# ScalarE's layer-0 step of a two-layer graph network: two neighbouring pieces change places

## The chip, the cores and the metric

The kernel runs on one core of one Trainium2 chip. The metric is the device time of one execution in microseconds. The engines are named as in the profile: PE is TensorE's matmul side and PEld its weight loads, DVE is VectorE, ACT is ScalarE, POOL is GpSimd and SP is SyncE; SPq and POOLq are their DMA queues.

## What is computed

Two edge-convolution layers on 50000 nodes of 128 features, with 25000 edges sorted by destination, and a residual at the end. Cut to what matters:

```python
h = jnp.maximum(_layernorm(x, axis=-1), 0.0)
# for each layer:
x_i = h[dst]; x_j = h[src]
m = _leaky(jnp.concatenate([x_i, x_j - x_i], axis=-1) @ W1 + b1) @ W2 + b2
h = _leaky(_layer_norm(segment_sum(m, dst, num_segments=50000), g, b))
# at the end:
x = x + h
```

## The kernel before

The edges are cut into 196 tiles of 128, and four tiles make a group, so there are 49 groups of 512 edges. The nodes are cut into 98 windows of 512 rows. For each engine the order of the work is written out by hand as a loop over steps, and semaphores join the loops; each engine executes its own list strictly as written. Layer 0 has 59 steps. In step `s` the engines work on different groups at once. With `g1 = s-1`, `n = s-5`, `r = s-6` and `u = s-10`, ACT goes through these pieces in a full step:

1. `e_n` (L602, four instructions): normalise the gathered destination rows of group `g1`.
2. `e_m` (L608), `e_hT` (L612), `e_yT` (L616), `e_hT` again (L619): copies out of PSUM for several groups.
3. `n_root` (L625): the square roots for the layer norms of this step. DVE needs them for `n_inv` (L739) and `n_shift` (L741), and raises `shift_made` after `n_shift`.
4. `take_nodes(w)` (L582): the first window of placed nodes is copied from the PSUM tile `b_p` to `w_out`. PE has filled `b_p` in `place(0, w)` (L808) by multiplying one-hot rows with the finished rows; the second `place` of the step waits for this copy, through `nodes_made`.
5. `e_yn` (L633, four instructions): normalise the finished rows of group `n`, with the scale and shift that `shift_made` announces. PE turns them in L881.
6. `e_zs` (L639): the sloped copy of the first matmul, after `z_summed`. DVE's `e_hidT` (L755) needs it.
7. `e_rows` (L594 and L643): rows of group `r` on their way to DRAM. They come out of the PSUM tile `b_f`, into which L881 writes next, so L881 waits for L643 through `rows_made`.
8. `e_v` (L647, L648): the scaled copies of what L881 turned.
9. `take_nodes` (L582) for the step's second window.

Placed nodes exist from step 10 on, finished rows in steps 5 to 53, and a new group `g1` up to step 49. So steps 10 to 49 hold pieces 4, 5 and 6 together, which is 40 full steps, and steps 50 to 53 are four draining steps with pieces 4 and 5 but no new group.

POOL fetches the rows of each group with eight indirect DMAs (L543 for destinations, L550 for sources) into one of four slots. It may start on group `g` once group `g-4` has been normalised by ACT (`i_normed`) and DVE (`normed`). DVE opens a step with `n_stats` (L709) on the newest group, which has to have landed, and `n_var` (L727) lets ACT's `n_root` go. After layer 0, POOL waits until every window has been stored before it gathers for layer 1, because layer 1 reads what layer 0 wrote. Layer 1 has a loop of its own, which the change does not touch.

Of the kernel before, what the change touches and what calls it, by code (L numbers as in the profile page):

```python
# [30 lines left out]
def build(nc, x, src, dst, weights, out):  # L31
# [30 lines left out]
    with ExitStack() as ctx:  # L62
# [194 lines left out]
        def flat(bank):  # L257
            return bank[:, :, :].rearrange("p a b -> p (a b)")
# [161 lines left out]
        def active(g):  # L420
            return 0 <= g < GROUPS

        def uses(g, ring):

            return g // ring + 1

        def need(eng, semaphore, count):
            if count > 0:
                eng.wait_ge(semaphore, count)
# [28 lines left out]
        def windows(u):  # L458

            return range(2 * u, 2 * u + 2) if active(u) else ()  # L460
# [107 lines left out]
        def columns(s):  # L568

            lo = 0 if active(s - 5) else 4  # L570
            hi = 12 if active(s) else 4
            return lo, hi
# [3 lines left out]
        def scalar_fast(act):  # L576

            def take_nodes(w):
                act.wait_ge(placed[0], w + 1)
                if w >= RO:  # L580
                    act.wait_ge(stored[0][w % RO], 16 * uses(w - RO, RO))
                nc.scalar.activation(w_out[:, w % RO, :, :], b_p[:, :, :], ACT.Copy).then_inc(nodes_made, 1)  # L582

            def raise_nodes(w):
                act.wait_ge(placed[1], w + 1)
                act.wait_ge(nodes_made, NODE_GROUPS + max(w - 1, 0))
                nc.scalar.activation(e_v[:, w % 2, :], flat(b_p), ACT.Copy).then_inc(nodes_sloped, 1)  # L587

            def mark_last(l, r):
                if r >= RP:  # L590
                    act.wait_ge(rows_out[l][r % RP], 16 * uses(r - RP, RP))
                elif l == 1:
                    act.wait_ge(rows_out[0][r], 16 * len(range(r, GROUPS, RP)))
                return nc.scalar.activation(e_rows[:, r % RP, :, D], last_cols[:, r * K:(r + 1) * K], ACT.Copy)  # L594

            for s in range(STEPS[0]):
                g1, g2, t, n, r, u = s - 1, s - 2, s - 4, s - 5, s - R0, s - R0 - 4
                if active(g1):
                    act.wait_ge(shift_made, norms.index(g1) + 1)
                    need(act, hi_turned, g1)  # L600
                    for k in range(K):
                        last = nc.scalar.activation(e_n[:, 0, k, :], e_x[:, g1 % RX, 0, k, :], ACT.Identity,  # L602
                                                    bias=n_shift[:, 4 + k:5 + k], scale=n_inv[:, 4 + k:5 + k])
                    last.then_inc(i_normed, 1)
                if active(g2):
                    act.wait_ge(m_summed, g2 + 1)
                    need(act, y_summed[0], g2 - RM + 1)
                    nc.scalar.activation(e_m[:, g2 % RM, :, :], b_m[:, :, :], ACT.Copy).then_inc(m_made, 1)  # L608
                if active(g1):
                    act.wait_ge(hj_turned, g1 + 1)  # L610
                    need(act, z_summed[0], g1)
                    nc.scalar.activation(e_hT[:, 1, :], flat(b_h), ACT.Relu).then_inc(hj_copied, 1)  # L612
                if active(t):
                    act.wait_ge(y_summed[0], t + 1)
                    need(act, y_turned, t)
                    nc.scalar.activation(e_yT[:, :], flat(b_y[t % 2]), ACT.Copy).then_inc(yT_copied[0], 1)  # L616
                if active(g1):
                    act.wait_ge(hi_turned, g1 + 1)
                    nc.scalar.activation(e_hT[:, 0, :], flat(b_h), ACT.Relu).then_inc(hi_copied, 1)  # L619
                if s in norms:  # L620
                    lo, hi = columns(s)
                    c = norms.index(s)
                    act.wait_ge(vars_made, c + 1)
                    need(act, inv_made[0], c)
                    nc.scalar.activation(n_root[:, lo:hi], n_var[:, lo:hi], ACT.Sqrt, bias=eps_col[:, 0:1],  # L625
                                         scale=1.0 / D).then_inc(rooted[0], 1)
                for w in windows(u)[0:1]:
                    take_nodes(w)
                if active(n):
                    act.wait_ge(shift_made, norms.index(s) + 1)  # L630
                    need(act, n_turned, n)
                    for k in range(K):
                        last = nc.scalar.activation(e_yn[:, k, :], b_e[:, k, :], ACT.Identity, bias=n_shift[:, k:k + 1],  # L633
                                                    scale=n_inv[:, k:k + 1])
                    last.then_inc(y_normed, 1)
                if active(g1):
                    act.wait_ge(z_summed[0], g1 + 1)
                    need(act, hid_made[0], g1)
                    nc.scalar.activation(e_zs[:, :], flat(b_z), ACT.Identity, bias=slope_b1[:, 0:1], scale=SLOPE).then_inc(z_sloped, 1)  # L639
                if active(r):  # L640
                    mark_last(0, r)
                    act.wait_ge(rows_summed, r + 1)
                    nc.scalar.activation(e_rows[:, r % RP, :, 0:D], b_f[:, :, :], ACT.Copy).then_inc(rows_made[0], 1)  # L643
                if active(n):
                    act.wait_ge(n_turned, n + 1)
                    need(act, leaked, n)
                    nc.scalar.activation(e_v[:, 0, :], flat(b_f), ACT.Identity, bias=high_b[:, 0:1], scale=vec_col[:, 2:3])  # L647
                    nc.scalar.activation(e_v[:, 1, :], flat(b_f), ACT.Identity, bias=low_b[:, 0:1],  # L648
                                         scale=slope_g[:, 0:1]).then_inc(scaled, 1)
                for w in windows(u)[1:2]:  # L650
                    take_nodes(w)

            for s in range(STEPS[1]):
                t, y, n, u = s - 2, s - 3, s - R1, s - R1 - 4
                for w in windows(u)[0:1]:
                    raise_nodes(w)
                if active(y):
                    act.wait_ge(m_finished, y + 1)
                    need(act, inv_made[1], y - 1)
                    if y == 0:  # L660
                        act.wait_ge(n_turned, GROUPS)
                    for k in range(K):
                        last = nc.scalar.activation(e_yn[:, k, :], b_e[:, k, :], ACT.Square, accum_out=q_sum[:, y % 2, k:k + 1])  # L663
                    last.then_inc(squared, 1)
                if active(t):
                    act.wait_ge(y_summed[1], t + 1)
                    need(act, m_finished, t)
                    if t == 0:
                        act.wait_ge(y_turned, GROUPS)
                    nc.scalar.activation(e_yT[:, :], flat(b_y[t % 2]), ACT.Copy).then_inc(yT_copied[1], 1)  # L670
                if active(y):
                    act.wait_ge(squared, y + 1)
                    nc.scalar.activation(q_root[:, y % 2, :], q_sum[:, y % 2, :], ACT.Sqrt, bias=eps_col[:, 0:1],
                                         scale=1.0 / D).then_inc(rooted[1], 1)
                    mark_last(1, y).then_inc(last_set, 1)
                for w in windows(u)[1:2]:
                    raise_nodes(w)
# [327 lines left out]
        @block.scalar  # L1005
        def _(act):
            act.wait_ge(flag_made, 1)
            ok = act.value_load(flag[0:1, 0:1], min_val=0, max_val=1)
            with act.If(ok == 1):
                scalar_fast(act)  # L1010
            with act.Else():
                scalar_general(act)
# [177 lines left out]
```

## Time and profile before

| | us |
|---|---|
| device time, median of 3 runs | 1180.38 |
| lowest and highest of the 3 | 1174.31 and 1181.69 |
| the profiled execution's own time | 1183.49 |
| its span in the trace | 1181.6 |
| ACT busy in the span | 594.4 (50%) |
| PE busy in the span | 935.1 (79%) |
| DVE busy in the span | 830.4 (70%) |
| POOL busy in the span | 738.2 (62%) |

The shares are means over a preparation of some 65 us, layer 0 up to 630 us and layer 1 after it, and these have different limits. ACT's 50% hides that it is busy for most of layer 0 and for little of layer 1. The profiled execution took about 3 us more than the median of the three runs, so a sum made in the trace is carried over to the median as a difference.

### The profile page before, as it was taken

Reading aid. Unit: us, or ns where it says so; the run is one execution under the profiler, and the core shown is the slowest. Engines: PE = TensorE matmul, PEld = TensorE weight load, DVE = VectorE, ACT = ScalarE, POOL = GpSimd, SP = SyncE. Lnnn points to the kernel's source line nnn. Section 1 sums busy time; section 2 is a strip of 40 time slices with the busy share of each in tenths; the row PEclk is TensorE's granted clock in tenths of the full one; section 3 lists DMA queues with packets and bytes.
Section 4 is the critical chain, followed back from the end, with each engine's and each line's share of the span. In section 5 each row is a group of like instructions: output and inputs, shape, how many; then the busy total and the mean of one; then the engine's idle time right before and its main releaser. Section 6 shows DMA issues by size and latency. Waiting matters only on the chain.

```text
span 1181.6 us, 21897 instructions
## 1 busy us (share of the span) xinstructions
PE 935.1 (79%) x5790; PEld 768.6 (65%) x5790; DVE 830.4 (70%) x2283; ACT 594.4 (50%) x1623; POOL 738.2 (62%) x705
## 2 busy tenths in 40 slices
PE   1248799998999898999755998989888798888862
PEld 1126677776777677777654786768667676776752
DVE  6857788887887787786521487777668777778643
ACT  0047888887888788788710232323222233232320
POOL 4757777777777777771005765766766667666334
PEclk9999999999999999899956688786878778787855
DMA  1223678877887778676554489999899898989775
GB/s 38 54 86 88 143 188 212 209 202 197 205 201 206 183 205 207 171 209 157 150 147 122 127 182 221 235 229 226 201 233 222 219 221 224 230 221 236 206 209 164
DMA packets 342941, 218.23 MB, mean 185 GB/s; under 512 B 30967, under 2 KB 320864, under 8 KB 342816
## 3 DMA queue, kind: packets, MB, share of 16 engines
q1 hardware_dynamic: 324000, 178.24, 59.6%
q0 software_dynamic: 18816, 38.57, 13.3%
q8 instruction: 48, 0.79, 0.3%
q14 instruction: 77, 0.63, 0.2%
HBM read 139.25 MB, written 77.41 MB: 183 GB/s over the span
## 4 chain that ended last, share of the span: by engine, by line
POOL 25%; SPq 25%; issue 16%; PE 13%; DMA 13%; ACT 5%; DVE 2%; POOLq 0%; DVEq 0%; ACTq 0%
POOL e_x L550 13%; SPq L498 13%; POOL e_x L543 10%; DMA b_rows<-e_rows 6%; SPq L495 3%; PE psum L808 3%; DMA out<-w_out 3%; SPq L434 2%; PE psum L816 2%; ACT e_n L602 2%; POOL w_out L566 2%; DMA e_x<-in_x,src_cols 2%; PE psum L911 1%; SPq L448 1%; SPq L497 1%
## 5 line engine op out<-in xcount | busy, mean ns | idle before, releaser
L550 POOL DMA_INDIRECT e_x<-h_rows,src_cols x196 | 208.0, 1061 | 148.2 <-DMA h_rows<-w_out 94.1
L808 PE MATMUL psum<-w_win,w_oh 113*128 113x128 f32 x1568 | 248.8, 309 | 42.8 <-ACT w_out L582 18.8
L808 PEld LDWEIGHTS psum<-w_win,w_oh 113*128 113x128 f32 x1568 | 227.0, 222 | 51.0 <-issue 27.7
L543 POOL DMA_INDIRECT e_x<-in_x,dst_idx x196 | 191.5, 977 | 80.7 <-issue 58.0
L550 POOL DMA_INDIRECT e_x<-in_x,src_cols x196 | 199.4, 1017 | 59.8 <-issue 58.9
L816 PE MATMUL psum<-e_same,e_m 128*128 128x136 f32 (+2 forms) x1168 | 198.2, 320 | 0.0
L816 PEld LDWEIGHTS psum<-e_same,e_m 128*128 128x128 f32 x1168 | 175.2, 226 | 26.8 <-issue 25.9
L587 ACT ACTIVATE e_v<-psum 128x512 f32<-128x512 f32 x98 | 58.6, 598 | 238.0 <-PE psum L808 124.1
L686 DVE TENSOR_SCALAR w_rel<-w_win,group_neg 112x4 f32<-112x4 f32 x196 | 55.7, 284 | 137.7 <-DMA w_win<-b_rows 136.9
L689 DVE TENSOR_TENSOR w_oh<-node_iota,w_rel 112x512 f32<-112x512 f32 x196 | 142.8, 729 | 6.8
L663 ACT ACTIVATE e_yn<-psum 128x128 f32<-128x128 f32 x196 | 51.6, 278 | 132.7 <-PE psum L911 132.7
L566 POOL TENSOR_TENSOR w_out<-e_n,e_x 128x512 f32<-128x512 f32 x50 | 69.6, 1392 | 77.2 <-DMA out<-w_out 63.9
L911 PE MATMUL psum<-w2c,e_yT 128*128 128x128 f32 x392 | 116.5, 387 | 0.0
L709 DVE BATCH_NORM_STATS2 n_stats<-e_x 128x6 f32<-128x128 f32 x392 | 80.4, 278 | 44.6 <-DMA e_x<-in_x,src_cols 43.6
L566 POOL TENSOR_TENSOR w_out<-e_hT,e_x 128x512 f32<-128x512 f32 x48 | 66.5, 1385 | 68.9 <-DMA out<-w_out 65.7
L908 PE MATMUL psum<-bias_rows,e_count 3*128 3x128 bf16 x196 | 47.3, 241 | 55.8 <-DMA e_count<-counts 45.2
L697 DVE TENSOR_TENSOR e_same<-e_line,dst_cols 128x576 f32<-128x576 f32 x98 | 89.5, 913 | 0.0
L911 PEld LDWEIGHTS psum<-w2c,e_yT 128*128 128x128 f32 x392 | 71.9, 229 | 16.4
L602 ACT ACTIVATE e_n<-e_x,n_shift,n_inv 128x128 f32<-128x128 f32 x196 | 80.5, 490 | 0.5 <-DVE n_shift L741 0.5
L582 ACT ACTIVATE w_out<-psum 128x512 f32<-128x512 f32 x98 | 58.3, 595 | 36.4 <-PE psum L808 17.7
L633 ACT ACTIVATE e_yn<-psum,n_shift,n_inv 128x128 f32<-128x128 f32 x196 | 73.6, 462 | 5.0 <-DVE n_shift L741 5.0
L898 PE MATMUL psum<-w1d,e_h1T 128*128 128x128 f32 x392 | 65.6, 323 | 13.0 <-DVE e_hidT L785 13.0
(149 smaller groups left out, 1603.7 us busy)
## 6 DMA issues: line engine op xcount, KB each, us to landing
w_win<-b_rows SPq DMA_DIRECT2D x784, 56.4 KB
e_line<-dst_lines SPq DMA_DIRECT2D x98, 288.0 KB, 5.4
b_rows<-e_rows SPq DMA_DIRECT2D x98, 258.0 KB, 3.9
h_rows<-w_out SPq DMA_DIRECT2D x98, 256.0 KB
e_x<-in_x SPq DMA_DIRECT2D x97, 256.0 KB, 6.3
out<-w_out SPq DMA_DIRECT2D x97, 256.0 KB, 5.3
e_x<-in_x,dst_idx POOLq DMA_INDIRECT x196
e_x<-in_x,src_cols POOLq DMA_INDIRECT x196
```

What stands on the lines that cost most here:

```text
L498: sp.dma_start(w_win[0:W, w % RW, j, :], b_dram[bass.ds(at, W), :]).then_inc(win_in[l][w % RW], 16)
L543: pool.indirect_dma_start(e_x[:, slot, 0, k, :], None, table, bass.IndirectOffsetOnAxis(dst_idx[:, g * K + k:g * K + k + 1], 0)).then_inc( ...
L550: pool.indirect_dma_start(e_x[:, slot, 1, k, :], None, table, bass.IndirectOffsetOnAxis(src_cols[:, g * K + k:g * K + k + 1], 0)).then_inc ...
L566: pool.tensor_tensor(w_out[:, w % RO, :, :], t_ring[w % RT], e_x[:, w % RX, 0, :, :], ALU.add).then_inc(nodes_raised, 1)
L602: last = nc.scalar.activation(e_n[:, 0, k, :], e_x[:, g1 % RX, 0, k, :], ACT.Identity, bias=n_shift[:, 4 + k:5 + k], scale=n_inv[:, 4 + k: ...
L633: last = nc.scalar.activation(e_yn[:, k, :], b_e[:, k, :], ACT.Identity, bias=n_shift[:, k:k + 1], scale=n_inv[:, k:k + 1])
L689: nc.vector.tensor_tensor(w_oh[0:W, w % RH, :, :], node_iota[0:W, :, :], w_rel[0:W, w % RW, :].unsqueeze(2).to_broadcast([W, K, P]), ALU.i ...
L697: nc.vector.tensor_tensor(e_same[:, m % RM, :, :], e_line[:, m % RB, :, :], dst_cols[:, m * K:(m + 1) * K].unsqueeze(2).to_broadcast([P, K ...
L709: of_x = nc.vector.bn_stats(n_stats[:, 4 + 4 * c + k, :], e_x[:, s % RX, c, k, :])
L808: last = nc.tensor.matmul(b_p[:, j, :], w_oh[0:W + 1, w % RH, j, :], w_win[0:W + 1, w % RW, j, 0:D], start=True, stop=True)
L816: return nc.tensor.matmul(flat(b_y[bank % 2])[:, at:at + hi - lo], e_m[:, g % RM, k, :], e_same[:, g % RM, k, lo:hi], start=False, stop=stop)
L911: last = nc.tensor.matmul(b_e[:, k, :], e_yT[:, k * P:k * P + P], w2c[:, :], start=False, stop=True)
```

## The change

In each step of layer 0, ACT now does piece 5 (`e_yn`) ahead of piece 4 (the first `take_nodes`). Nothing is added or removed, and no semaphore changes. The lists of PE, DVE, POOL and SP are the same instruction for instruction.

```diff
@@ -624,8 +624,6 @@
                     need(act, inv_made[0], c)
                     nc.scalar.activation(n_root[:, lo:hi], n_var[:, lo:hi], ACT.Sqrt, bias=eps_col[:, 0:1],
                                          scale=1.0 / D).then_inc(rooted[0], 1)
-                for w in windows(u)[0:1]:
-                    take_nodes(w)
                 if active(n):
                     act.wait_ge(shift_made, norms.index(s) + 1)
                     need(act, n_turned, n)
@@ -633,6 +631,8 @@
                         last = nc.scalar.activation(e_yn[:, k, :], b_e[:, k, :], ACT.Identity, bias=n_shift[:, k:k + 1],
                                                     scale=n_inv[:, k:k + 1])
                     last.then_inc(y_normed, 1)
+                for w in windows(u)[0:1]:
+                    take_nodes(w)
                 if active(g1):
                     act.wait_ge(z_summed[0], g1 + 1)
                     need(act, hid_made[0], g1)
```

On ACT, in the middle of layer 0, one full step from `n_root` on reads like this before, with the semaphores that each instruction waits for (`psum7` is `b_p`, `psum5` is `b_e`):

```order
L625 ACTIVATE n_root<-n_var,eps_col 128x12 [waits inv_made0,vars_made]
L582 ACTIVATE w_out<-psum7 128x512 [waits stored0_0,placed0]
L633 ACTIVATE e_yn<-psum5,n_shift,n_inv 128x128 [waits n_turned,shift_made]
L633 ACTIVATE e_yn<-psum5,n_shift,n_inv 128x128 x3
L639 ACTIVATE e_zs<-psum1,slope_b1 128x512 [waits hid_made0,z_summed0]
L594 ACTIVATE e_rows<-last_cols 128x4 [waits rows_out0_1]
L643 ACTIVATE e_rows<-psum6 128x4x128 [waits rows_summed]
```

The same place in the changed kernel, where L633 is now L631:

```order
L625 ACTIVATE n_root<-n_var,eps_col 128x12 [waits inv_made0,vars_made]
L631 ACTIVATE e_yn<-psum5,n_shift,n_inv 128x128 [waits n_turned,shift_made]
L631 ACTIVATE e_yn<-psum5,n_shift,n_inv 128x128 x3
L582 ACTIVATE w_out<-psum7 128x512 [waits stored0_0,placed0]
L639 ACTIVATE e_zs<-psum1,slope_b1 128x512 [waits hid_made0,z_summed0]
L594 ACTIVATE e_rows<-last_cols 128x4 [waits rows_out0_1]
L643 ACTIVATE e_rows<-psum6 128x4x128 [waits rows_summed]
```

The copy of the placed nodes has moved behind four instructions that wait for DVE's shift. On ACT again, in a draining step, before:

```order
L625 ACTIVATE n_root<-n_var,eps_col 128x4 [waits inv_made0,vars_made]
L582 ACTIVATE w_out<-psum7 128x512 [waits stored0_2,placed0]
L633 ACTIVATE e_yn<-psum5,n_shift,n_inv 128x128 [waits n_turned,shift_made]
L633 ACTIVATE e_yn<-psum5,n_shift,n_inv 128x128 x3
L594 ACTIVATE e_rows<-last_cols 128x4 [waits rows_out0_2]
```

and in the changed kernel:

```order
L625 ACTIVATE n_root<-n_var,eps_col 128x4 [waits inv_made0,vars_made]
L631 ACTIVATE e_yn<-psum5,n_shift,n_inv 128x128 [waits n_turned,shift_made]
L631 ACTIVATE e_yn<-psum5,n_shift,n_inv 128x128 x3
L582 ACTIVATE w_out<-psum7 128x512 [waits stored0_2,placed0]
L594 ACTIVATE e_rows<-last_cols 128x4 [waits rows_out0_2]
```

Here too the copy has moved behind `e_yn`, with no `e_zs` after it.

## Rows read from the trace of the kernel before

**Rows 1.** Busy time per engine in two stretches, before and after the first placed nodes

```profile
core 0: us, PE busy (x) PEld busy (x) DVE busy (x) ACT busy (x) POOL busy (x), PEclk, DMA share, GB/s
116.09:144.64 28.55, 22.92 (x149) 17.34 (x148) 20.33 (x76) 23.65 (x55) 21.84 (x22) 1.00 0.62 144
144.64:276.55 131.91, 120.33 (x850) 99.64 (x848) 106.81 (x387) 115.89 (x262) 100.19 (x104) 1.00 0.80 202
```

**Rows 2.** What POOL waited for between 55 and 560 us (total, times, longest)

```profile
POOL e_x L543 <- ACT e_n L602: 7.3, 2, 7.0
```

**Rows 3.** Timeline of POOL, first gather of groups 11 and 48 (in time order)

```profile
142.24 1.25 POOL L543 DMA_INDIRECT e_x<-in_x,dst_idx  x1 [0.30 <-issue]
...
525.73 0.95 POOL L543 DMA_INDIRECT e_x<-in_x,dst_idx  x1 [0.30 <-issue]
```

**Rows 4.** Timeline of ACT, one undisturbed full step

```profile
303.83 0.29 ACT L625 ACTIVATE n_root<-n_var,eps_col 128x12 f32<-128x12 f32 x1
304.23 0.60 ACT L582 ACTIVATE w_out<-psum 128x512 f32<-128x512 f32 x1
304.73 1.50 ACT L633 ACTIVATE e_yn<-psum,n_shift,n_inv 128x128 f32<-128x128 f32 x4
306.10 0.71 ACT L639 ACTIVATE e_zs<-psum,slope_b 128x512 f32<-128x512 f32 x1
...
306.84 0.60 ACT L643 ACTIVATE e_rows<-psum 128x512 f32<-128x512 f32 x1
308.25 0.78 ACT L647 ACTIVATE e_v<-psum,high_b,vec_col 128x512 f32<-128x512 f32 x1 [0.81 <-PE psum L881]
```

**Rows 5.** Timeline of ACT, a step before any placed nodes exist

```profile
129.51 0.29 ACT L625 ACTIVATE n_root<-n_var,eps_col 128x12 f32<-128x12 f32 x1
130.31 1.51 ACT L633 ACTIVATE e_yn<-psum,n_shift,n_inv 128x128 f32<-128x128 f32 x4 [0.50 <-DVE n_shift L741]
131.70 0.69 ACT L639 ACTIVATE e_zs<-psum,slope_b 128x512 f32<-128x512 f32 x1
```

**Rows 6.** What ACT waited for between 60 and 560 us, `e_yn` alone

```profile
ACT e_yn L633 <- DVE n_shift L741: 5.0, 8, 0.8
```

**Rows 7.** Timeline of PE in the step of rows 4

```profile
306.64 1.06 PE L808 MATMUL psum<-w_win,w_oh 113*128 113x128 f32 x8
307.58 0.63 PE L881 MATMUL psum<-ident,e_yn 128*128 128x128 f32 x4
```

**Rows 8.** As rows 1, ACT alone, cut at starts of `e_n` (four a step)

```profile
276.55:289.77 13.22, 1.64 (x4) 1.00 0.64 165
289.77:391.27 101.50, 16.43 (x40) 1.00 0.81 205
391.27:404.87 13.60, 1.64 (x4) 1.00 0.64 167
465.75:478.67 12.92, 1.64 (x4) 0.96 0.69 178
478.67:491.09 12.42, 1.64 (x4) 0.77 0.68 173
```

**Rows 9.** Timeline of DVE, then ACT, where gathers landed late

```profile
279.59 1.65 DVE L709 BATCH_NORM_STATS2 n_stats<-e_x 128x6 f32<-128x128 f32 x8 [4.74 <-DMA e_x<-in_x,src_cols]
...
282.87 0.30 ACT L625 ACTIVATE n_root<-n_var,eps_col 128x12 f32<-128x12 f32 x1 [2.30 <-DVE n_var L727]
...
471.77 0.30 ACT L625 ACTIVATE n_root<-n_var,eps_col 128x12 f32<-128x12 f32 x1 [2.00 <-DVE n_var L727]
```

**Rows 10.** Timeline of ACT, then PE, in the first draining step

```profile
564.44 0.60 ACT L582 ACTIVATE w_out<-psum 128x512 f32<-128x512 f32 x1 [1.04 <-PE psum L808]
...
565.18 1.13 PE L808 MATMUL psum<-w_win,w_oh 113*128 113x128 f32 x8
567.15 0.63 PE L881 MATMUL psum<-ident,e_yn 128*128 128x128 f32 x4 [0.85 <-ACT e_rows L643]
```

**Rows 11.** Timeline of POOL between the layers

```profile
629.70 0.94 POOL L550 DMA_INDIRECT e_x<-h_rows,src_cols  x1 [94.13 <-DMA h_rows<-w_out]
```

## The prediction

> **What bounds the kernel now.** I first cut layer 0 into stretches by engine, then followed ACT's own list through one step, and last asked what the other engines wait for.
>
> From the first placed nodes on, ACT is busy 115.89 of 131.91 us and PE 120.33 [rows 1]. That stretch holds 13 steps of 10.15 us, and the ten between two disturbances take 10.15 us each as well (101.50 / 10, [rows 8]). So steady a period is that of a closed loop, and ACT's step shows which one. There is no idle time before the copy to `w_out`, `e_yn`, `e_zs` or L643. The wait of 0.81 us before `e_v` is for L881 on PE [rows 4], and L881 in turn starts at 307.58, just after ACT's L643 ended at 307.44 [rows 4, 7]. ACT waits only for answers to what it has itself just done, so whatever is added ahead of L643 lengthens the step.
>
> POOL is a second bound, very near. From 55 us on it waited for ACT's `e_n` twice, 7.3 us in all, 7.0 of it at once [rows 2], and then issued gathers without a pause: groups 11 to 48 take it (525.73 - 142.24) / 37 = 10.36 us each [rows 3], a little more than ACT's 10.15. So the gathers slip against ACT until one lands too late. Three steps show it. They last 13.22, 13.60 and 12.92 us [rows 8]; in the first, DVE sat idle 4.74 us for the gather and ACT 2.30 us for DVE [rows 9]. They cost 3.07 + 3.45 + 2.77 = 9.29 us over 10.15. After the third, the clock granted to PE fell (0.77 on average, so partly 1.2 GHz in place of 2.4), and that step took 12.42 us, 2.27 more.
>
> **The swap in a full step.** A step without placed nodes shows what lies behind `n_root` when nothing fills it: `e_yn` starts 130.31 - 129.51 = 0.80 us later, 0.50 of that idle for DVE's shift, and `e_zs` 1.39 us after `e_yn` [rows 5]. In a full step the copy starts 0.40 us after `n_root`, `e_yn` 0.50 after the copy, and `e_zs` 1.37 after that: 306.10 - 303.83 = 2.27 us in all [rows 4]. The copy is nearly free now, because it stands where ACT would wait. In the new order it is 0.80 to `e_yn`, 1.39 to the copy and 0.50 to `e_zs`, together 2.69 us. **Each of the 40 full steps gets 0.42 us more ahead of `e_zs`.** The bounds are 0.12 (if `e_yn` could start 0.50 us after `n_root`, though no row has it sooner than 0.80) and 0.50 (the whole wait is new). I take 0.42, since the same two DVE instructions stand between.
>
> Is it hidden further on? Behind the copy `e_zs`, L643, L881, `e_v` and the next step's `e_n` each follow directly on the one before, so all move by 0.42. PE's second `place` waits for the copy. It starts at 306.64 now, and L881 0.94 us later [rows 7]. The copy would start 2.19 us after `n_root`, at 306.02, and end at 306.62. The place then starts some 0.1 us later and would let L881 go at 307.7, but L643, moved by 0.42, lets it go only at 308.0. So no second delay comes on top, and nothing is hidden either: 40 x 0.42 = **+16.8 us**.
>
> **What the longer step gives back.** POOL's list is untouched and it waits for no slot, so its gathers land when they did. At the first late gather ACT waited 2.30 us with `n_root` [rows 9]. By then 13 full steps have moved ACT by 13 x 0.42 = 5.5 us, so the gather is 3 us early and the 3.07 us vanish. By the second, ACT has moved by 24 x 0.42 - 3.07 = 7.0 us, against a lateness of 2.7 (13.60 - 10.15, less the 0.77 us that a late step loses after its wait, 3.07 - 2.30). By the third it has moved by 31 x 0.42 - 6.52 = 6.5 us, against the 2.00 of [rows 9]. All three are absorbed: **-9.3 us**. A step of 10.57 us is above POOL's 10.36, so no new lateness has a cause.
>
> **The clock.** It fell once, after the third late step; the two others left it at 1.00 [rows 8]. With the late step gone I take the 2.27 us as gone too: **-2.3 us**. The Trainium skill ("TensorE: Matmul & The Clock Gate", section "Why this matters for your kernels") asks for no long idle gaps between bursts of matmuls, since the clock drops after one. By that rule the drop goes with the gap, and the sum is mine. The trace agrees in one gap of three; were the drop to have another cause and stay, the sum would be 2.3 us higher.
>
> **The draining steps.** There ACT waits 1.04 us for the place before it copies, from 563.40 on [rows 10], where `n_root` (0.3 us) ended; so `n_root` started near 563.1. Swapped, `e_yn` no longer stands behind that wait, but the copy starts 2.19 us after `n_root`, at 565.3 instead of 564.44. The second place follows a copy's start by 0.74 us and lasts 1.13 [rows 10], so it ends near 567.2, and L881, now at 567.15, follows it: +0.1 us. In the other three steps I allow up to 0.4 each way and take **+0.4 us** for all four, between -1.5 and +1.5. POOL, which waits 94.13 us until all is stored and starts at 629.70 [rows 11], and layer 1 behind it simply move.
>
> **Sum:** 16.8 - 9.3 - 2.3 + 0.4 = +5.6 us. The profiled execution took 1183.49 us and would take 1189.1. The median of the three runs is 3.1 us lower, and I apply the difference to it: 1180.4 + 5.6 = **1186.0 us**. The three runs spread over 7.4 us; about 1% is what a measurement of this kernel can tell from no change.
>
> **Rivals.**
>
> *The late gathers stay.* If a late landing comes from what the DMA queues do at that point of the program, and not from POOL's slipping, it moves along with the steps and nothing is given back: 16.8 + 0.4 = +17.2, or 1197.6 us, 1.5% slower. For it speaks that each landing came late all at once, by over 4 us, where ten steps before the second had not one microsecond of it [rows 8]. Against it, 3 to 5 us of slack are new at each of the three places, which absorbs a fresh delay too. It passes 1% once 6 us of the 11.6 are kept, that is, two of the three late steps.
>
> *POOL alone is the bound.* If layer 0 runs at the pace of the gathers, only what is above 10.36 us counts: 40 x 0.21 = 8.4 us, and the drain may give 1.5 back: +7, 1187.3 us. This is nearly the forecast by another road.
>
> *Faster.* If the shift comes early, so that a step gains 0.12 us only, while the late steps and the clock's fall vanish and the drain gives its best, it is 40 x 0.12 - 11.6 - 1.5 = -8 us, 1172. Against it: ACT waited for the shift eight times between 60 and 560 us, 5.0 us in all [rows 6], and the ordinary case is the 0.50 of [rows 5].
>
> *PE's clock falls in the longer step.* PE is busy 91% of a full step now and would be 87%. A partly halved step costs 2.27 us [rows 8]; in a third of the 40 that is +30 us, 1213 with the rest. Against it: in the three steps before 144.64 PE was busy only 80% (22.92 of 28.55) and the clock was 1.00 [rows 1].
>
> That the swap does nothing is excluded in the full steps, since ACT executes its list as written.
>
> **How the numbers follow.** The forecast and POOL alone, its near relative, get 0.68 together; the late gathers staying, wholly or for the most part, 0.24; faster 0.05; the clock 0.03. The first group lies within 1%. Faster by over 1% is the far end of that rival, 0.03. Slower by over 1%, above +11.8 us, takes the clock and most of the second case, 0.25. The range runs from 1179 (the forecast less the drain's best end and the runs' scatter) to 1199 (the full 17.2 with the drain's worst end).
>
> **What the changed profile would show.** A wait of about 0.5 us for `n_shift` before `e_yn` in every full step, over 20 us in total where it was 5.0; `e_zs` 2.69 us after `n_root`; a step of 10.57 us; DVE waiting less for gathers and more for `n_root`; no step of 13 us, and the clock at 1.00 up to the drain; POOL's first gather of layer 1 near 635 us. If that one starts near 647, the second case holds. If the wait before `e_yn` is there but the step still takes 10.15 us, my reading of ACT as a closed loop is wrong.

## The result, and the profile after

The changed kernel took 1184.47 us, median of 20 runs (1179.66 to 1192.16), beside 1180.36 us for the kernel before, median of 20 (1171.07 to 1187.14). The ratio is 1.0043, 95% interval 1.0025 to 1.0061, so it is slower by 5.1 us, between 3.0 and 7.2 (the medians themselves lie 4.1 us apart). The forecast was 5.6 us more, and 1186.0 us for the median. Its profiled execution took 1185.82 us.

The page of the changed kernel, its first two lines of busy time:

```profile
span 1184.0 us, 21897 instructions
...
PE 937.1 (79%) x5790; PEld 763.8 (65%) x5790; DVE 827.3 (70%) x2283; ACT 591.6 (50%) x1623; POOL 741.3 (63%) x705
```

The span is 2.4 us longer, and nothing moves on this page that would say why. Layer 0 has to be cut at starts of `e_n`. All comparisons below use the same 39 steps, from the `e_n` of step 10 to that of step 49. First this stretch before and after, ACT's `e_n` alone (us, busy, PEclk, DMA share, GB/s):

```profile
144.64:551.97 407.33, 64.08 (x156) 0.99 0.78 198
```

```profile
146.83:555.76 408.93, 64.07 (x157) 1.00 0.79 197
304.11:314.59 10.48, 1.64 (x4) 1.00 0.81 200
```

39 steps take 1.60 us more than before. They are all alike, 10.48 like the one shown: 39 x 10.485 is 408.9. The three steps of 12.92 to 13.60 and the one of 12.42 us of [rows 8] have no counterpart.

One full step on ACT, timeline of the changed kernel, beside [rows 4]:

```profile
308.02 0.30 ACT L625 ACTIVATE n_root<-n_var,eps_col 128x12 f32<-128x12 f32 x1
308.82 1.50 ACT L631 ACTIVATE e_yn<-psum,n_shift,n_inv 128x128 f32<-128x128 f32 x4 [0.50 <-DVE n_shift L741]
310.20 0.61 ACT L582 ACTIVATE w_out<-psum 128x512 f32<-128x512 f32 x1
310.68 0.71 ACT L639 ACTIVATE e_zs<-psum,slope_b 128x512 f32<-128x512 f32 x1
...
311.34 0.63 ACT L643 ACTIVATE e_rows<-psum 128x512 f32<-128x512 f32 x1
```

`e_yn` starts 0.80 us after `n_root` with an idle 0.50 for the shift, and `e_zs` 2.66 us after `n_root` where it was 2.27. L643 starts 3.32 us after `n_root`, which was 3.01. So 0.39 us arrive at `e_zs`, 0.31 at L643, and 10.485 - 10.15 = 0.335 in the step. L643 copies what PE's L873 wrote. The timeline of PE, first L873 in the step of [rows 4] in the kernel before, then the step of the changed kernel:

```profile
305.75 1.05 PE L873 MATMUL psum<-w,e_h1T 128*128 128x128 f32 x8
```

```profile
309.94 1.05 PE L873 MATMUL psum<-w,e_h1T 128*128 128x128 f32 x8
310.95 1.13 PE L808 MATMUL psum<-w_win,w_oh 113*128 113x128 f32 x8
312.11 0.63 PE L881 MATMUL psum<-ident,e_yn 128*128 128x128 f32 x4
```

Before, L643 started at 306.84, 0.04 us after L873's end; now it starts at 311.34, 0.35 us after it. The second `place` starts 0.75 us after its copy, and by the 0.94 us of [rows 7] it would let L881 go at 311.89. L643 ends at 311.97 and L881 starts 0.14 us behind that, at 312.11, as far behind as before.

What ACT waited for between 60 and 560 us after the change (total, times, longest), the row for `e_yn`:

```profile
ACT e_yn L631 <- DVE n_shift L741: 22.0, 44, 0.5
```

What DVE waited for there, the row for gathers, first before and then after:

```profile
DVE n_stats L709 <- DMA e_x<-in_x,src_cols: 43.6, 29, 5.3
```

```profile
DVE n_stats L709 <- DMA e_x<-in_x,src_cols: 0.4, 2, 0.2
```

In this execution DVE never waited over 0.2 us for a gather. Its wait for `n_root` ahead of `n_inv` went from 46.0 to 91.5 us, as the prediction said. The first draining step, timeline of ACT and then of PE, beside [rows 10]:

```profile
567.14 0.32 ACT L625 ACTIVATE n_root<-n_var,eps_col 128x4 f32<-128x4 f32 x1
568.02 1.51 ACT L631 ACTIVATE e_yn<-psum,n_shift,n_inv 128x128 f32<-128x128 f32 x4 [0.56 <-DVE n_shift L741]
569.40 0.61 ACT L582 ACTIVATE w_out<-psum 128x512 f32<-128x512 f32 x1
```

```profile
570.16 1.13 PE L808 MATMUL psum<-w_win,w_oh 113*128 113x128 f32 x8 [0.80 <-ACT w_out L582]
571.12 0.60 PE L881 MATMUL psum<-ident,e_yn 128*128 128x128 f32 x4
```

The copy starts 2.26 us after `n_root` and L881 3.98 us after it; before, `n_root` started at 563.07 and L881 came 4.08 us after it. POOL's first gather of layer 1, beside [rows 11]:

```profile
633.27 0.94 POOL L550 DMA_INDIRECT e_x<-h_rows,src_cols  x1 [92.29 <-DMA h_rows<-w_out]
```

It is 3.57 us later than before: 2.19 were there already at the stretch's start (146.83 against 144.64, ahead of every full step), 1.60 are the stretch, and -0.22 the rest. Layer 1 then took 1.2 us less.

### The profile page after: what moved, and what is told of

Read it like the earlier page. It is cut to its first block, busy times and chain, and to the rows that moved or that the text cites. A ratio compares the mean times of both kernels' runs of the same rounds, so it can differ in the third digit from the quotient of the medians.

```text
span 1184.0 us, 21897 instructions
## 1 busy us (share of the span) xinstructions
PE 937.1 (79%) x5790; PEld 763.8 (65%) x5790; DVE 827.3 (70%) x2283; ACT 591.6 (50%) x1623; POOL 741.3 (63%) x705
## 4 chain that ended last, share of the span: by engine, by line
PE 31%; SPq 20%; ACT 15%; issue 11%; DMA 10%; POOL 10%; DVE 2%; ACTq 0%; POOLq 0%; DVEq 0%
SPq L498 10%; PE psum L808 8%; ACT e_n L602 6%; POOL e_x L550 6%; DMA out<-w_out 4%; PE psum L868 3%; PE psum L866 3%; PE psum L873 3%; DMA b_rows<-e_rows 3%; SPq L495 3%; PE psum L860 3%; PE psum L881 3%; POOL w_out L566 3%; ACT e_v L648 2%; PE psum L816 2%
## 5 line engine op out<-in xcount | busy, mean ns | idle before, releaser
L550 POOL DMA_INDIRECT e_x<-h_rows,src_cols x196 | 205.4, 1048 | 146.7 <-DMA h_rows<-w_out 92.3
L543 POOL DMA_INDIRECT e_x<-in_x,dst_idx x196 | 196.4, 1002 | 80.9 <-issue 58.5
L816 PE MATMUL psum<-e_same,e_m 128*128 128x136 f32 (+2 forms) x1168 | 195.1, 317 | 0.0
L816 PEld LDWEIGHTS psum<-e_same,e_m 128*128 128x128 f32 x1168 | 172.5, 223 | 26.5 <-issue 25.1
L686 DVE TENSOR_SCALAR w_rel<-w_win,group_neg 112x4 f32<-112x4 f32 x196 | 62.9, 321 | 145.5 <-DMA w_win<-b_rows 142.7
L689 DVE TENSOR_TENSOR w_oh<-node_iota,w_rel 112x512 f32<-112x512 f32 x196 | 137.4, 701 | 6.8
L911 PE MATMUL psum<-w2c,e_yT 128*128 128x128 f32 x392 | 113.9, 379 | 0.0
L631 ACT ACTIVATE e_yn<-psum,n_shift,n_inv 128x128 f32<-128x128 f32 x196 | 73.7, 456 | 24.5 <-DVE n_shift L741 24.5
L739 DVE RECIPROCAL n_inv<-n_root 128x12 f32<-128x12 f32 (+2 forms) x54 | 11.9, 221 | 91.5 <-ACT n_root L625 91.5
```

Of the source, the lines that this page charges most:

```text
L543: pool.indirect_dma_start(e_x[:, slot, 0, k, :], None, table, bass.IndirectOffsetOnAxis(dst_idx[:, g * K + k:g * K + k + 1], 0)).then_inc( ...
L550: pool.indirect_dma_start(e_x[:, slot, 1, k, :], None, table, bass.IndirectOffsetOnAxis(src_cols[:, g * K + k:g * K + k + 1], 0)).then_inc ...
L689: nc.vector.tensor_tensor(w_oh[0:W, w % RH, :, :], node_iota[0:W, :, :], w_rel[0:W, w % RW, :].unsqueeze(2).to_broadcast([W, K, P]), ALU.i ...
L816: return nc.tensor.matmul(flat(b_y[bank % 2])[:, at:at + hi - lo], e_m[:, g % RM, k, :], e_same[:, g % RM, k, lo:hi], start=False, stop=stop)
L911: last = nc.tensor.matmul(b_e[:, k, :], e_yT[:, k * P:k * P + P], w2c[:, :], start=False, stop=True)
```

## The experiments

After the result three readings were open. (A late step, here and below, is one in which DVE waited for a gather that landed late.) **The sum**: each step pays the swap, and the gathers, which no longer come late, give most of it back. **POOL sets the pace**: the 39 steps last what the gathers need, whatever ACT's order. **Chance**: whether gathers come late has nothing to do with ACT's step, and this one trace happened to have none.

### A pad in place of the swap

The kernel before, with a small ACT instruction ahead of `e_zs` in every full step:

```diff
+                    if windows(u):
+                        nc.scalar.activation(pad[:, :], dst_cols[:, 0:192], ACT.Copy)
                     nc.scalar.activation(e_zs[:, :], flat(b_z), ACT.Identity, bias=slope_b1[:, 0:1], scale=SLOPE).then_inc(z_sloped, 1)
```

> The order of before, with one added ACTIVATE on ScalarE ahead of e_zs in every step that has placed nodes: a copy of 192 columns into a tile that nobody reads. I estimate 0.33 us for it (0.17 us from L594 to L643 plus 188 more columns at the rate of the larger copies). Theory (the swap costs by lengthening ScalarE's loop, and a longer loop is what keeps the gathers from coming late): steps of 10.45 to 10.55 us, no step of 13 us, the clock at 1.00 until the drain, and a time like that of the changed kernel, ratio 1.002 to 1.006. Rival (late gathers have a cause of their own, and the order of the two pieces happened to avoid it): the three late steps are still there on top of the longer steps, ratio 1.011 to 1.014.

Measured: ratio 1.0005, interval 0.9980 to 1.0029. The stretch of 39 steps, its one late step and ten steps after it, by starts of `e_n`:

```profile
145.62:551.96 406.34, 64.01 (x156) 1.00 0.81 199
186.97:200.26 13.29, 1.65 (x4) 1.00 0.67 168
200.26:303.67 103.41, 16.42 (x41) 1.00 0.79 202
```

The timeline of ACT in a full step of it:

```profile
309.84 0.38 ACT L641 ACTIVATE pad<-dst_cols 128x192 f32<-128x192 f32 x1
310.09 0.71 ACT L642 ACTIVATE e_zs<-psum,slope_b 128x512 f32<-128x512 f32 x1
```

The pad holds ACT for 0.25 us, and the ordinary step is 10.34 us, 0.19 longer. 39 x 0.19 = 7.4 us should be there, and the stretch is 1.0 us shorter than in the first trace of the kernel before and 0.3 us longer than the mean of its three traces told of below. There is one late step, where the expectation had none and its rival three. So an addition that has nothing to do with the order is given back too, which speaks against the order of the two pieces as such keeping the gathers in time.

### One gather less per group

Both kernels with seven gathers in place of eight from group 4 on: the fourth destination tile of each slot is not fetched anew, so the sums use old rows there. POOL then has room, and what is left is ACT's own price.

```diff
-                for k in range(K):
+                for k in range(K if g < RX else K - 1):
                     pool.indirect_dma_start(e_x[:, slot, 0, k, :], None, table,
...
-                    dve.wait_ge(xi_in[s % RX], 64 * uses(s, RX))
+                    dve.wait_ge(xi_in[s % RX], 64 + 48 * (uses(s, RX) - 1))
```

The kernel before with this edit:

> The order of before, but POOL leaves out one of the eight gathers of each group from the fifth group on (destination rows of the fourth tile; the tile keeps the rows of an earlier group). POOL then needs about 9.1 us for a group. Theory (late steps come from POOL slipping against ScalarE's 10.15 us): every full step takes 10.15 us, no late step, the clock stays at 1.00, 11.6 us less than before, 1168 to 1170 us, ratio 0.990. Rival (late landings come from the DMA queues at their points of the program): one or more steps of 13 us stay. Rival (POOL's issue is the bound of all steps): steps fall below 10.15 us, towards 9.1.

The changed kernel with it:

> The changed order with the same gather left out as in e2. Theory: steps of 10.48 to 10.49 us as in the changed kernel, nothing to give back since nothing is late in e2 either, so the swap shows its whole price: 40 x 0.34 = 13.4 us more than e2, about 1182 us, ratio to before 1.000 to 1.003. Rival (the swap costs only what lies above POOL's pace): with POOL faster it would cost more than 13.4 us or nothing; if the swap's cost is hidden elsewhere, e3 equals e2.

Measured: ratios to the kernel before of 0.9907 (0.9888 to 0.9927) and 1.0029 (0.9998 to 1.0060), 1181.00 and 1196.60 us. The 39 steps of the two, by starts of `e_n`:

```profile
145.00:540.72 395.72, 64.12 (x156) 1.00 0.80 196
```

```profile
145.04:554.12 409.08, 64.13 (x156) 1.00 0.77 190
```

What POOL waited for in the first of them, against [rows 2]:

```profile
POOL e_x L543 <- ACT e_n L602: 49.3, 35, 7.0
```

With POOL waiting for slots in nearly every group, no step is late in either, and the swap costs its whole price: 13.36 us in the trace, 39 x 0.34, and 15.6 us between the medians (14.5 by the two ratios). This is the strongest reading of the study, and it is one of the price alone. DVE takes a group's rows 17 us after its last gather here, so a landing that is a few us late could not show, and the edit also moves an eighth less of gathered rows. It also gives the two floors against which eight-gather traces can be held: 395.7 us for the old order, 409.1 for the new one. The kernel before is 11.6 us above its floor and the changed kernel lies on its own.

The same edit on the kernel before was run once more, beside the runs below:

> e2_before_7g once more, to stand beside e5 on one chip. Both theories below expect the same of it: steps of 10.15 us, none late, ratio to before 0.990 to 0.992.

It gave 0.9917 (0.9887 to 0.9947), and 395.73 us for the 39 steps, the same floor. (The execution that was traced took 1191.37 us, the longest of its eleven; that time was not lost in these steps.)

### A shorter step

The kernel before, with the step's second `take_nodes` ahead of `e_v`, where ACT has 0.81 us to wait [rows 4]:

```diff
+                for w in windows(u)[1:2]:
+                    take_nodes(w)
                 if active(n):
                     act.wait_ge(n_turned, n + 1)
...
-                for w in windows(u)[1:2]:
-                    take_nodes(w)
```

> The order of before, with the second copy of placed nodes moved from the end of the step to ahead of e_v, into the 0.81 us that ScalarE waits there for L881. ScalarE's own loop would fall from 10.15 to about 9.77 us (0.48 us off the end of the step, 0.1 us more before e_v, since the copy waits for PE's second place). Theory (POOL with 10.36 us for a group is the next bound, right behind): steps follow POOL, the 40 full steps take 404 to 408 us instead of 407 plus, with more late gathers and time 1176 to 1181 us, ratio 0.996 to 1.000. Rival (ScalarE alone bounds layer 0): 40 x 0.38 = 15 us less, 1165 us, ratio 0.987.

and the same with seven gathers:

> The order of e4_second together with the left-out gather of e2_before_7g (destination rows of the fourth tile from the fifth group on). Theory (ScalarE's loop sets the step as long as the gathers come in time): all 40 full steps take 9.66 us, as the undisturbed ones of e4_second did, none is late, 40 x 0.49 = 19.6 us less than e2_before_7g, ratio to before 0.973 to 0.976. Rival (9.66 us is under what POOL can do even with seven gathers, about 9.1 us plus its stalls, or PE's 9.1 us of work in a step binds): late steps appear again and the ratio stays above 0.98.

Measured: 1.0007 (0.9976 to 1.0039) with eight gathers, 0.9848 (0.9825 to 0.9871) with seven. The 39 steps of the first, an undisturbed step and its longest:

```profile
145.07:549.88 404.81, 63.90 (x157) 0.99 0.80 199
154.73:164.39 9.66, 1.64 (x4) 1.00 0.88 212
414.29:430.16 15.87, 1.64 (x5) 0.89 0.66 152
```

What its DVE waited for between 100 and 560 us, and then the 39 steps of the one with seven gathers:

```profile
DVE n_stats L709 <- DMA e_x<-in_x,src_cols: 51.4, 24, 7.3
```

```profile
145.03:522.28 377.25, 63.89 (x157) 1.00 0.82 204
```

An ACT step shorter by 0.49 us is worth 18.5 us in the trace when POOL has room (377.25 against 395.72), and 2.5 us when it hasn't (404.81 against 407.33, and 1.2 against the mean of three traces told of below); most of the rest goes into six late steps of 12.1 to 15.9 us and one of 12.42 behind one of them, at a clock of 0.75. In this one trace, and by the ratio of 1.0007, a shorter ACT step buys next to nothing with eight gathers. That is what the second reading says, and for shorter steps it holds. The seven-gather version was expected at 0.973 to 0.976 and came out at 0.985. It was run again with its own base beside it:

> e5_second_7g once more, beside e2_before_7g. Its layer 0 was 17.4 us shorter than that of e2 in the traces, but the two ratios (0.9848 and 0.9907, on two chips) differ by 0.6% only, some 7 us. Theory (a chip's own layer 1, 546 to 563 us in the nine traces so far, made the difference): on one chip the ratio between the two kernels is 0.984 to 0.987, that is 16 to 19 us. Rival (part of what layer 0 gains is lost again in layer 1): the ratio is 0.990 to 0.995, and the stretch from POOL's first gather of layer 1 to the end is 6 to 12 us longer in this kernel than in e9.

Measured 0.9811 (0.9772 to 0.9849), 1165.95 us beside 1180.62 for the base: 14.7 us (13.9 without the base's slowest run, 12.6 by the two ratios), of 16.2 in the traces' stretches (379.55 against 395.73). That lies between the bounds expected of the two explanations, so whether a part of what layer 0 gains is lost again behind it stays open. The traces don't show layer 1 taking it: from POOL's first gather of layer 1 to the end it was 560.1 us against 565.5 for the base, and 555.0 against 560.4 in the first pair. From the `e_n` of step 49 to that gather the shorter step took 80.9 and 79.3 us against 78.2 and 78.3. But single traces can't settle it, since layer 1 alone took between 552 and 564 us in three executions of the kernel before, and between 546 and 560 in three of the changed one.

### Something useful in the new wait

The changed kernel, with `mark_last` (L594, 0.1 us of ACT's time) moved from ahead of L643 into the idle half microsecond ahead of `e_yn`:

```diff
+                if active(r):
+                    mark_last(0, r)
                 if active(n):
                     act.wait_ge(shift_made, norms.index(s) + 1)
...
                 if active(r):
-                    mark_last(0, r)
                     act.wait_ge(rows_summed, r + 1)
```

> The changed order, with the small copy L594 (128x4, 0.24 us) moved from behind e_zs into ScalarE's wait for the shift, ahead of e_yn. Theory (only what stands in that wait is free): the wait before e_yn shrinks from 0.50 to about 0.3 us, the step falls from 10.485 by 0.10 us to about 10.39 (L643 may then wait for PE's L873 in turn), which is POOL's pace; at most one late step, 2 to 4 us less than the changed kernel, ratio to before 0.999 to 1.003. Rival (the order, not the unfilled wait, makes the step longer): the step stays at 10.48.

Measured: 1.0007 (0.9977 to 1.0038) against the kernel before. ACT's timeline in a full step, and then its 39 steps and the late one among them:

```profile
306.33 0.30 ACT L625 ACTIVATE n_root<-n_var,eps_col 128x12 f32<-128x12 f32 x1
306.53 0.20 ACT L594 ACTIVATE e_rows<-last_cols 128x4 f32<-128x4 f32 x1
307.13 1.50 ACT L633 ACTIVATE e_yn<-psum,n_shift,n_inv 128x128 f32<-128x128 f32 x4 [0.40 <-DVE n_shift L742]
```

```profile
144.83:552.23 407.40, 64.08 (x156) 1.00 0.79 198
165.59:177.74 12.15, 1.65 (x5) 1.00 0.75 179
```

`e_yn` still starts 0.80 us after `n_root`: the moved instruction hides wholly, the wait shrinks to 0.40, and the step is 10.39 us. So the new wait is real cover, and the swap's price is that the copy no longer uses it.

### The two kernels again

Whether gathers come late differs from one execution to the next, so each kernel was traced twice more. The changed kernel:

> The changed kernel once more, on the chip of e5 and e6. Theory (its longer step leaves the gathers room, whatever the run): again 39 steps of 10.48 to 10.49 us between the first placed nodes and the last group, none late, ratio 1.002 to 1.006. Rival (it was luck that no gather was late in its first trace): one or more steps above 11 us.

> The changed kernel once more, for its trace alone. If the longer step (10.49 us) keeps the gathers in time, the 39 steps take 408.9 to 409.5 us with no step over 11 us, as in the two traces so far (408.93 and 409.24), beside 404 to 407.5 us with two to four late steps in the three traces of the kernel before. If late landings come by chance whatever the step's length, one or two late steps of 12 to 13 us show here and the stretch takes 411 to 415 us.

The kernel before:

> The kernel before, one look, to count its late steps a second time. Theory (a step of 10.15 us leaves next to no room, so long landings of a gather show whenever they come): two to four steps above 11 us between the first placed nodes and the last group, the stretch of 39 steps again 403 to 410 us. Rival (the three late steps of the first trace were an accident of that execution): none, and the stretch takes 39 x 10.15 = 395.9 us, which would make the changed kernel some 13 us longer in such executions.

> The kernel before, a third look, with the same two expectations as e11: two to four late steps and 403 to 410 us, or none and 395.9 us.

The second run of the changed kernel, timed, gave 1.0022 (1.0002 to 1.0043), which is 2.6 us more than the kernel before, between 0.2 and 5.1; the other three are single executions. The 39 steps by starts of `e_n`, of the changed kernel's second and third trace:

```profile
145.02:554.26 409.24, 64.14 (x156) 1.00 0.79 197
```

```profile
144.50:554.99 410.49, 64.14 (x157) 1.00 0.79 197
522.32:534.01 11.69, 1.65 (x4) 1.00 0.74 186
```

and of the second and third trace of the kernel before:

```profile
147.01:553.53 406.52, 64.08 (x157) 1.00 0.79 198
```

```profile
145.38:549.69 404.31, 64.07 (x156) 0.99 0.81 200
372.44:385.06 12.62, 1.65 (x5) 0.95 0.70 178
385.06:397.46 12.40, 1.64 (x4) 0.77 0.71 179
```

Held against the floors of the seven-gather kernels:

| | 39 steps, us | above its floor | steps late by a gather |
|---|---|---|---|
| before, three traces | 407.33, 406.52, 404.31 | 11.6, 10.8, 8.6 | 3, 4, 2 |
| after, three traces | 408.93, 409.24, 410.49 | -0.2, 0.2, 1.4 | 0, 0, 1 |

Late steps are those of 11.69 us or more in which DVE waited over 2.9 us for a gather. In the mean the kernel before loses 10.3 us to them and to the clock behind them, and the changed one 0.5. The swap costs 13.4 and saves 9.9: +3.5 us (409.55 - 406.05), inside both timed intervals, 3.0 to 7.2 and 0.2 to 5.1. Against **chance** stand nine late steps in three traces and one in three; even odds would put nine or more of ten on that side about once in ninety. The third trace of the changed kernel fell between its two expectations, with one late step, but a short one.

The start of the changed kernel's first trace, 2.2 us late, is not the swap's: of the other five traces, the one of the kernel before that begins at 147.01 is late in the same way, and both of the changed kernel start at 144.5 to 145.0.

### What a late gather looks like

These rows are from traces already told of. In the third trace of the kernel before, timeline of POOL and then of DVE around the late step at 196.7 us:

```profile
192.23 0.95 POOL L550 DMA_INDIRECT e_x<-in_x,src_cols  x1 [0.31 <-issue]
193.48 1.43 POOL L550 DMA_INDIRECT e_x<-in_x,src_cols  x1 [0.30 <-issue]
```

```profile
193.40 0.69 DVE L689 TENSOR_TENSOR w_oh<-node_iota,w_rel 112x512 f32<-112x512 f32 x1
...
199.47 0.68 DVE L709 BATCH_NORM_STATS2 n_stats<-e_x 128x6 f32<-128x128 f32 x3 [4.72 <-DMA e_x<-in_x,src_cols]
```

The group's last gather holds POOL for 1.43 us where the one ahead takes 0.95, beside a `w_oh` of DVE that reads two tiles. `n_stats` can start 4.56 us after that gather's end; 1.6 to 1.9 us is usual. The Trainium skill ("GPSIMD Engine Reference", section "Specifications") says that GpSimd shares its SBUF interfaces with VectorE and contends with VectorE instructions that have two SBUF inputs; the trace agrees, with 1.43 against 0.95 us. In these 39 steps of the nine traces with eight gathers, 345 gathers took 1.2 us or more, and each overlapped a `w_oh` or an `e_same`; of the 1874 that overlapped neither, none took so long.

Over all nine traces, all 18 late steps have a last gather stretched to 1.23 us or more. No group whose last gather took under 1.2 us came late. But of 138 groups with a stretched last gather, 120 were in time: 14 of 23 in the three traces of the kernel before, and 67 of 68 in those of the changed one. In the third trace of the changed kernel nearly every last gather is stretched, and one came late. Its POOL and DVE, in an ordinary step and in that one:

```profile
507.69 1.23 POOL L550 DMA_INDIRECT e_x<-in_x,src_cols  x1 [0.30 <-issue]
...
518.08 1.32 POOL L550 DMA_INDIRECT e_x<-in_x,src_cols  x1 [0.30 <-issue]
```

```profile
510.61 1.64 DVE L709 BATCH_NORM_STATS2 n_stats<-e_x 128x6 f32<-128x128 f32 x8 [0.98 <-DMA e_x<-in_x,src_cols]
...
523.31 1.65 DVE L709 BATCH_NORM_STATS2 n_stats<-e_x 128x6 f32<-128x128 f32 x8 [3.21 <-DMA e_x<-in_x,src_cols]
```

The landings are 1.69 and 3.91 us after the last gather's end. ACT, in the late step:

```profile
526.61 0.30 ACT L625 ACTIVATE n_root<-n_var,eps_col 128x12 f32<-128x12 f32 x1 [0.28 <-DVE n_var L727]
528.23 1.51 ACT L631 ACTIVATE e_yn<-psum,n_shift,n_inv 128x128 f32<-128x128 f32 x4 [1.31 <-DVE n_shift L741]
```

A landing of 3.91 us costs the changed kernel 1.20 us (11.69 - 10.49), while in the kernel before one of 3.45 cost 1.81 and one of 4.56 cost 2.84. Before, a step loses all of a landing above 1.7 us, and now all above 2.7.

What tells the late from the others is POOL's place against ACT's step, measured from the end of a group's last gather to where that step's `n_root` would start without the wait. It doesn't shrink without end. In the kernel before it is 8 to 10 us behind a late step and falls until it settles at 6.3 to 6.4, with POOL at 10.1 to 10.2 us a group (behind the two drops of PEclk it stayed at 10.2 instead, to the end of the groups). All nine late steps began from 5.6 to 5.8, after a slip of some 0.5 us or more (once over two steps), most of which is the stretched gather's own length; only two other groups came as near, and landed 1.68 and 2.26 us after their last gather. In the changed kernel the place settles at 6.7 to 6.9 in two traces and at 8.0 to 8.4 in the first, with POOL at 10.50, 10.52 and 10.49 us a group. POOL waits for no slot meanwhile. That the gathers which get longer beside DVE's `w_oh` and `e_same` are what holds its pace to that of the step fits the rows, but no run varied it.

A late landing is no rare event of the queues: it belongs to a part of the step, and comes in every step, for gathers that nobody waits for yet. By the packets of the gathers' queue in the first traces of the two kernels, a gather that ended 2.5 to 5.8 us ahead of an `n_root` had its last packet moved 3.5 and 3.7 us after its end in the mean (109 and 111 gathers), and one that ended 6.3 to 9.8 us ahead 1.6 and 1.4 us (102 and 112). A stretched gather isn't needed either. With seven gathers, 32 of the 39 last gathers of the kernel before end 2.8 us ahead of an `n_root` and take 0.94 to 0.96 us, and they land 3.1 to 5.6 us after their end by their semaphore, unseen. So a stretch is the push over the edge, near 6 us ahead of `n_root`, and in the changed kernel the last gather stays on the near side of it. Three things stay open: why 8 of the 23 last gathers in the nine traces that came to 5.8 us or less still landed in time, the one late gather of the changed kernel, which began from 6.9, and what fills the queues there. SP issues the stores of `h_rows` 5.1 us ahead of `n_root` (at 298.72 for the one at 303.83 in the kernel before), but no run moved them.

## Why the prediction was right

**The size.** Forecast +5.6 us, measured +5.1 (3.0 to 7.2), inside the likeliest case; the second timing, 2.6 (0.2 to 5.1), lies below it. Part of the agreement is luck. The swap was priced 3.4 us too dear and what comes back 1.7 us too high, so that two errors partly cancel, and of the measured 5.1 us the 39 steps hold 3.5 in the mean of the traces; the rest is not placed.

**ACT's list as a closed loop: right.** An addition ahead of L643 reaches every step, by the swap (0.34 of 0.39 us), the pad (0.19 of 0.25), and in reverse in the shorter step. The wait for the shift is there 44 times with 22.0 us in total.

**0.42 us per step: mis-sized.** It was 0.335. Two parts are missing. `e_zs` comes 2.66 us after `n_root` and not 2.69. And of the 0.39 that arrive there, 0.08 are gone by L643: it used to start 0.04 us after PE's L873 ended, so ACT held there a little, and now that wait is covered. The prediction took every start behind `e_zs` as moving along. 40 x 0.335 = 13.4 us stands in place of 16.8, and the two seven-gather kernels show the same 13.4.

**Late gathers, -9.3, and the clock, -2.3: the sizes near, the reason half wrong.** Together 11.6 us were to come back, and 9.9 did in the mean of three traces each. "Its gathers land when they did" and "all three are absorbed" name the step that failed. POOL did not keep its 10.36 us while ACT fell behind; it went to 10.50, the length of the new step, so no 5.5 or 7.0 us of slack ever built up. What the longer step gave was a place some 0.4 us earlier against ACT in two traces and 1.8 in one, out of the part of the step where gathers land late (one late step in three traces for nine), and the one that came cost 1.20 us. The rival "the late gathers stay" is thereby wrong at 17.2 us. But its remark that a landing comes late all at once describes the rows better than a slow slip does: a slip of 0.5 us takes the last gather from a landing of some 1.7 us to one of 3.5 to 5.1.

**"POOL alone is the bound", 7 us: half true.** It is the bound for a step shorter than about 10.4 us, where ACT's gains bring next to nothing, and no longer for one of 10.49.

**The clock in the gap.** In the three traces of the kernel before, PEclk fell after two of nine late steps, to 0.77 over the step behind it [rows 8] and to 0.77 again above. It stayed at 1.00 after the one late step of the changed kernel. Nothing in PE's idle time tells the two from the seven: its longest single idle was 1.71 to 1.75 us in each of the nine. But in all fourteen traces no step of the 39 had a clock under 0.99 unless it was late itself or came right behind a late one. With fewer such gaps the drop goes; the term's -2.3 us was right for this trace and is -1.5 in the mean of three (two drops of 2.3 us in three traces). The prediction's rival of a clock that falls in the longer step was not seen; its price of 1213 us was added up wrongly, as 1186.0 and 30 give 1216.

**The draining steps, +0.4: within scatter.** From the `e_n` of step 49 to layer 1's first gather it was 77.7, 78.0 and 77.6 us before and 77.5, 78.2 and 79.3 after.

**DVE's waits: not a mark of the change.** In the first trace DVE waited 0.4 us for gathers, as forecast; in the second and third it was 39.3 and 41.2 us, as much as before. Those are waits of about 1 us in nearly every step, while POOL's place stays at 6.7 to 6.9 us, and cost ACT nothing.

## What to carry to other kernels

A copy that stands in another engine's answer time is nearly free there, and moving it out shows up once per step; read its price between two starts on the in-order engine, and follow it past the next two waits, one of which may hold some slack. Where a second engine runs at nearly the same pace, the difference of two orders is not their difference per step: every kernel above with eight gathers needed 404 to 411 us for the 39 steps, and the 18.5 us of the shorter step appeared only when the second engine had room. Relieve that engine first, and take the floor without it as the yardstick. And a landing that seems to be late by chance may be the usual one of another part of the step: look at the transfers that nobody waits for, too.

## What was not expected of the hardware

A row-gathering instruction of POOL takes 0.94 to 0.95 us with 0.30 us behind it, and 1.2 to 1.46 us in some of the cases in which it runs beside a two-input DVE instruction. POOL's pace comes into step with a loop that it does not wait for: 10.1 to 10.2 us a group beside a step of 10.15, and 10.5 beside one of 10.49. A gather's rows are usable 1.6 to 1.9 us after the instruction ends as a rule, but 3.1 to 5.6 us after it when it ends in the wrong part of the step, and the change comes within half a microsecond of place.
